# First expert layer of a mixture as three products of rounded halves, with its first operand split by ScalarE and GpSimd

### What is the reference?

```python
def _moe(tokens, router_w, w1, b1, w2, b2):          # 8 experts, 64 -> 64 -> 64, two per token
    logits = tokens @ router_w.T
    rw, re = jax.lax.top_k(jax.nn.softmax(logits), 2)
    rw = rw / jnp.maximum(rw.sum(-1, keepdims=True), 1e-12)
    combine = zeros((N, E)).at[arange(N)[:, None], re].set(rw)
    out = tokens
    for e in range(8):
        h = gelu(tokens @ w1[e] + b1[e], approximate=False)
        out = out + combine[:, e:e + 1] * (h @ w2[e] + b2[e])
    return out

h = h + L0_attn(_layernorm(h))
h = h + _moe(_layernorm(h), ...)      # the stage of the change
h = h + L1_attn(_layernorm(h))        # retention
h = h + L1_ffn(_layernorm(h), ...)    # second mixture
```

### Which lines change?

The weights `fw1` are split once, by GpSimd, into a rounded part `fw1H` and a rest `fw1L`. For each group ScalarE copies `ztm` into a rounded `ztmH` (`round_z`), and GpSimd takes the rest `ztmL` (`low_z`). `hidden` then forms three float32r products for each half of the rows instead of one in fp32, and the first unit of each group waits for `low_z` of its group. `round_z` of the next group stands in ScalarE's program in the third of four rounds of a group, ahead of `evac_out`; that of group 0 follows the end of the attention. `low_z` of group 0 stands in GpSimd's program between the norms of groups 9 and 10. Besides, the counting semaphores of chained VectorE instructions are merged into one, with the same waits.

```diff
+        fw1H = sb("fw1H", [P, E * D], F32R)
+        fw1L = sb("fw1L", [P, E * D], F32R)
...
+                ztmH = sb("ztmH", [P, 2, 2, TW], F32R, experts)
+                ztmL = sb("ztmL", [P, 2, 2, TW], F32R, experts)
...
-            link = chain(v, ph + "ln_v", g, 3)
+            link = chain(v, "dve_step")
...
             if ph == "m":
                 p.wait_ge(S("mz_ready"), g + 1)
-                p.sem_inc(S("mz_written"), 1)
...
                 if late(g, 1) or u >= 2:
                     pe.wait_ge(S("mh_act"), U * g + u - 1)
-                for h in range(2):
-                    mm = pe.matmul(ps[:, 2 * (u % 2) + h, 0:TW], fw1[half[h], P * e:P * e + P], ztm[half[h], par, c, :], start=True, stop=True)
+                if u == 0:
+                    pe.wait_ge(S("mzl_ready"), g + 1)
+                for n, (w, z) in enumerate(((fw1H, ztmH), (fw1L, ztmH), (fw1H, ztmL))):
+                    for h in range(2):
+                        mm = pe.matmul(ps[:, 2 * (u % 2) + h, 0:TW], w[half[h], P * e:P * e + P], z[half[h], par, c, :], start=(n == 0), stop=(n == 2))
                 mm.then_inc(S("mh_mm"), 1)
...
+            link(p.tensor_copy(fw1H[:, :], fw1[:, :]))
+            p.tensor_tensor(fw1L[:, :], fw1[:, :], fw1H[:, :].bitcast(F32), ALU.subtract)
...
+        def round_z(s, g, par):
+            if late(g, 2):
+                s.wait_ge(S("mh_mm"), 8 * (g - 1))
+            s.wait_ge(S("mzt_ready"), 2 * g + 2)
+            s.activation(ztmH[:, par, :, :], ztm[:, par, :, :], ACT.Copy).then_inc(S("mzh_ready"), 1)
...
             s.wait_ge(S("attn_free"), 1)
+            round_z(s, 0, 0)
...
+                    if k == 2 and ahead is not None:
+                        round_z(s, ahead, 1 - par)
...
             for g in range(NG):
+                if g == NG - 1:
+                    low_z(p, 0, 0)
                 moe_center_p(p, "m", g, g % 2)
                 moe_norm_p(p, "m", g, g % 2)
...
+        def low_z(p, g, par):
+            p.wait_ge(S("mzh_ready"), g + 1)
+            p.tensor_tensor(ztmL[:, par, :, :], ztm[:, par, :, :], ztmH[:, par, :, :].bitcast(F32), ALU.subtract).then_inc(S("mzl_ready"), 1)
...
             def step(g, par, ahead, far):
+                if ph == "m" and ahead is not None:
+                    low_z(p, ahead, 1 - par)
```

More of the change, by code:

```diff
@@ L370, in ln_var_v @@
             v.wait_ge(S(ph + "sq_ready"), g + 1)
-            link = chain(v, ph + "ln_v", g, 3, start=2)
+            link = chain(v, "dve_step")
             link(v.tensor_reduce(three(ln_var[:, par]), four(sq[:, par]), X, ALU.add))
@@ L398, in next_norms_v, with chain @@
             yield
-        def chain(eng, name, g, per, start=0):
-            k = [start]
+        stepped = dict(dve_step=0, pool_step=0)
+        def chain(eng, name):
             def link(ins):
-                k[0] += 1
+                stepped[name] += 1
                 ins.then_inc(S(name), 1)
-                eng.wait_ge(S(name), g * per + k[0])
+                eng.wait_ge(S(name), stepped[name])
             return link
@@ L425, in moe_sum_v @@
         def moe_sum_v(v, ph, g, par):
-            link = chain(v, ph + "sum_v", g, 1)
+            link = chain(v, "dve_step")
             link(v.tensor_reduce(three(ln_sum[:, par]), grp(g), X, ALU.add))
@@ L433, in moe_var_v @@
             v.wait_ge(S(ph + "sq_ready"), g + 1)
-            link = chain(v, ph + "var_v", g, 1)
+            link = chain(v, "dve_step")
             link(v.tensor_reduce(three(ln_var[:, par]), four(sq[:, par]), X, ALU.add))
@@ L908, in top_two @@
         def top_two(v, ph, g):
-            link = chain(v, ph + "top_v", g, 11)
+            link = chain(v, "dve_step")
             v.wait_ge(S(ph + "lg_ready"), g + 1)
@@ L938, in weights @@
         def weights(v, ph, g):
-            link = chain(v, ph + "wgt_v", g, 4 if ph == "m" else 2)
+            link = chain(v, "dve_step")
             v.wait_ge(S(ph + "tanh_ready"), g + 1)
@@ L1587, in _ @@
         def _(v):
-            once = link = chain(v, "v_once", 0, 0)
+            once = link = chain(v, "dve_step")
             v.memset(ones[:, :], 1.0).then_inc(S("v_set"), 1)
@@ L1734, in _ @@
             p.tensor_tensor(tx["m"][:, 5:6], tx["m"][:, 4:5], nhalf[:, 0:1], ALU.pow).then_inc(S("root_ready"), 1)
-            once = link = chain(p, "p_once", 0, 0)
+            once = link = chain(p, "pool_step")
             attn_p(p)
```

### What did one profiled run look like?

One profiled execution on the slowest core, in us unless ns is written; L12 is line 12 of the kernel. 1 busy time (PEld: TensorE's weight loads), 2 busy tenths in 40 slices (PEclk: granted clock), 3 DMA queues, 4 the chain that ended last, 5 costly groups with the idle time before them and its releaser, 6 DMA issues. The chain is left out here.

```text
span 1173.0 us, 15217 instructions
## 1 busy us (share of the span) xinstructions
PE 1033.6 (88%) x5807; PEld 594.4 (51%) x5807; DVE 719.0 (61%) x1313; ACT 430.1 (37%) x640; POOL 251.1 (21%) x172
## 2 busy tenths in 40 slices
PE   2689967599999979999996899998499999999996
PEld 0234445377776735454443777776244444444442
DVE  1899779634445466767675688887345555555541
ACT  1010035233333344544442223232155555555543
POOL 1000034144434440000001344444111111111100
PEclk9699989799999999999997899999599999999999
DMA  8975030000000000000000000000365544565462
GB/s 183 201 154 122 0 85 1 1 2 1 1 1 1 1 27 1 1 1 1 1 1 0 28 15 27 28 28 1 79 136 113 111 110 110 127 147 110 110 137 64
DMA packets 41976, 66.49 MB, mean 57 GB/s; under 512 B 30608, under 2 KB 32624, under 8 KB 40112
## 3 DMA queue, kind: packets, MB, share of 16 engines
q1 hardware_dynamic: 41408, 64.86, 24.7%
q10 hardware_dynamic: 432, 0.59, 0.2%
q0 software_dynamic: 64, 0.07, 0.0%
HBM read 60.11 MB, written 5.36 MB: 56 GB/s over the span
## 5 line engine op out<-in xcount | busy, mean ns | idle before, releaser
L1273 ACT ACTIVATE hc<-ps 128x768 f32<-128x768 f32 x176 | 133.1, 808 | 142.1 <-PE ps L610 142.1
L416 POOL TENSOR_TENSOR ln_rs<-ln_ve,nhalf 128x12 f32<-128x12 f32 x44 | 101.3, 2303 | 334.9 <-DVE ln_ve L373 227.9
L1030 DVE SCALAR_TENSOR_TENSOR zc<-ztm,cS 128x768 f32<-128x768 f32 x88 | 92.6, 1055 | 98.0 <-DMA cS<-router_weights 64.3
L610 PE MATMUL ps<-zc,gw1x 64*128 64x384 f32 x704 | 138.7, 513 | 9.5 <-DVE zc L1030 9.5
L619 PE MATMUL ps<-hc,gw 128*64 128x384 f32 x704 | 132.7, 499 | 0.0
L979 DVE TENSOR_TENSOR hc<-hact,ps 128x768 f32<-128x768 f32 x88 | 83.9, 953 | 57.5 <-PE ps L547 36.2
L1549 PE MATMUL ps<-ring,ident 128*128 128x512 f32 x224 | 100.0, 608 | 4.6 <-DVE ring L1645 2.5
L842 DVE TENSOR_TENSOR zs<-sig,ps 128x768 f32<-128x768 f32 x44 | 42.0, 954 | 94.5 <-PE ps L314 90.9
L610 PEld LDWEIGHTS ps<-zc,gw1x 64*128 64x128 f32 x704 | 61.1, 187 | 67.8 <-issue 24.1
L1239 ACT ACTIVATE hact<-ps,fb 128x768 f32<-128x768 f32 x88 | 74.5, 897 | 55.3 <-PE ps L537 55.2
L619 PEld LDWEIGHTS ps<-hc,gw 128*64 128x64 f32 x704 | 42.8, 136 | 75.9 <-issue 55.4
(11 more groups left out here) (220 smaller groups left out, 1700.5 us busy)
## 6 DMA issues: line engine op xcount, KB each, us to landing
cS<-router_weights SPq DMA_DIRECT2D x88, 384.0 KB, 8.7
rows<-in_x_rows_dram SPq DMA_DIRECT2D x24, 528.0 KB, 11.5
tabc<-in_tables_dram SPq DMA_DIRECT2D x11, 384.0 KB, 3.0
out_dram<-hid SPq DMA_DIRECT2D x8, 384.0 KB, 11.1
xch<-in_x_dram SPq DMA_DIRECT2D x2, 1024.0 KB, 10.3
lnbuf<-in_x_dram SPq DMA_DIRECT2D x2, 1024.0 KB, 21.6
wdyn<-dynamic_weights SPq DMA_DIRECT2D x8, 144.0 KB, 3.2
out_dram<-hid SPq DMA_DIRECT2D x4, 256.0 KB, 3.7
```

The lines of the kernel that those rows point to most:

```text
L416: p.tensor_tensor(ln_rs[:, par], ln_ve[:, par], nhalf[:, :], ALU.pow).then_inc(S(ph + "rs_ready"), 1)
L610: mm = pe.matmul(ps[:, 2 * (u % 2) + h, 0:TW], gw1x[half[h], P * e:P * e + P], zc[half[h], k, :], start=True, stop=True)
L1030: v.scalar_tensor_tensor(zc[:, k:k + 2, :], ztm[:, par, q // 4, :].unsqueeze(1).to_broadcast([P, 2, TW]), 1.0, cS[:, q // 4, e:e + 2, :], ...
L1273: s.activation(hc[:, u % 4], ps[:, b:b + 2, 0:TW], ACT.Relu).then_inc(S("xh_act"), 1)
```

### What were the times without the change?

| | of before |
|---|---|
| time, median of 3 runs | 1175.29 us |
| span of the profiled execution | 1173.0 us |
| TensorE busy over the span | 1033.6 us (88%) |
| VectorE, ScalarE, GpSimd busy | 719.0, 430.1, 251.1 us |
| first `hidden` of the first mixture starts | 415.58 us |
| TensorE busy in 540 to 570 us and 570 to 600 us, of 30 us each | 28.39 and 28.61 us |
| VectorE, ScalarE, GpSimd busy in 570 to 600 us | 19.19, 14.88, 0.00 us |
| granted TensorE clock in 540 to 600 us | 1.00 |

### What was predicted before the run?

The prediction took the 1.55 us loop from spread through VectorE's product to the next spread as the bound. It summed 8.5 (late start) + 0.5 (clock) - 1 (earlier Gelu) = 8 us, so 1175.3 becomes 1183 us, range 1174 to 1189.

### Faster or slower?

The kernel now needs 1.9% more time.

The changed kernel took 1197.41 us, the median of four runs (1189.87 to 1201.61), against 1175.16 us of the kernel before: a ratio of 1.0187, with a 95% interval of 1.0153 to 1.0221. It is slower by 22 us; whether by more than 2% the interval leaves open. The ratio compares fast executions: one of the kernel before, at 1198.36 us, was slow and does not count in it. The profiled execution took 1193.38 us, with a span of 1191.6 us against 1173.0, so the trace can account for 18.6 us of it.

The account below looks back on a forecast made before the run.

Parts of the forecast that it names:

- Cheaper hidden products would bring hardly anything: TensorE's hidden products: 9 to 13 us less TensorE time becomes a wait for VectorE; 1 us of gain allowed.
- The first group would start 8.5 us late: Stage start: TensorE's first hidden product waits for GpSimd's rest of group 0, until near 424.1 instead of 415.58 us.
- The clock would stay low a little longer, 0.5 us: Stage start: TensorE's longer idle time may keep its clock low a little longer, costing 0.5 us.
- GpSimd is idle later in the stage, so its subtraction costs zero: Later groups of the stage: GpSimd is idle there, so its added work was priced at zero.
- ScalarE's rounding fills idle time: Once a group, ahead of the output copy: ScalarE's rounding fills idle time and costs zero.

### Why was the prediction wrong: the late start was priced right, the subtraction not at all and the clock too low?

The forecast was 1183 us, slower by 8 us, in a range of 1174 to 1189 us. The direction was right. The measured time is 1197.4 us, 22 us slower (ratio 1.0187, interval 1.0153 to 1.0221), nearly three times as much and outside the range.

The main cause of the measured outcome is GpSimd's part of the split, in two ways. At the start of the stage TensorE waits 9.57 us for it, which is worth 8.9 us. In every group behind, GpSimd's subtraction of 1.83 us holds up a VectorE comparison of 96 elements a row that reads two SBUF operands (1.16 us instead of 0.26), VectorE's product for TensorE comes later by as much, and the group grows from 19.08 to 19.97 us; over nine groups that is 8.1 us. With nothing changed but the moment of the subtraction, the groups were back at 19.06 to 19.09 us and the kernel took 1184.6 us; with the subtraction of the first group moved ahead of a norm as well, it took 1178.9 us, 1.0034 of the time before.

Step by step:

- **Cheaper hidden products would bring hardly anything (1 us allowed).** Right. The argument was that spread, VectorE's product and the next spread make a loop of 1.55 us on two shared banks. The distance was 1.55 us before and after. With the subtraction left out in most groups, a group with float32r products took 19.08 us, the same as with fp32 before. With the fp32 products put back and all else kept, a group took 20.09 us instead of 19.97, at most 1.3 us in the whole stage, and the VectorE comparison was held 0.11 us longer there. What TensorE saves became a wait for VectorE. Only a small part of the wait in the trace is of that kind: ahead of the spreads TensorE sat idle for 12.4 us before and for 24.9 us in the changed kernel, and for 14.9 us when only the moment of the subtraction was changed. So some 10 us of the added idle time come from VectorE being held, and 2.5 us from the cheaper products.
- **The first group would start 8.5 us late.** Right, at 8.9 us. The order of GpSimd's program gave it: the rest of group 0 could not start before the norm of group 9 was done. That operation took 1.80 us and not the 1.48 of the centring used for its price.
- **The clock would stay low a little longer, 0.5 us.** The second step that failed: far too small. In the profiled execution it cost 4.9 us. The granted clock was at half, 1.2 GHz, from about 418 to 431 us, again from about 442 to 452, and once more from 486 to 490, in a middle group. Ahead of the second fall the norm of group 10, the subtraction for group 1 and VectorE's router steps came together (three router steps of 0.17, 0.17 and 0.26 us took 1.43, 1.12 and 1.75 us), and TensorE was busy for only 0.08 us between 441 and 442. With TensorE kept busy by 26 spare products during the first wait, the clock stayed at 1.00 in all three places, and first group and the next two were 2.6 and 2.3 us shorter. That the later falls follow from the first is not shown: in that run TensorE idled behind the first group as well (0.44 us busy between 444 and 447), and the clock stayed up.
- **GpSimd is idle later in the stage, so its subtraction costs zero.** This is the step that failed most: it cost 8.1 us. The row for 570 to 600 us, a middle stretch of the stage, did show GpSimd with 0.00 us of 30, and so the work was taken as free. Whether an idle engine's work is free depends also on what it does to its neighbour: VectorE runs many short two-input instructions on SBUF exactly then, and the critical loop goes through VectorE. The prediction had itself just named VectorE as the limit of the stage, and should have asked next what the change does to VectorE.
- **ScalarE's rounding fills idle time.** Right. It takes 0.84 us once a group, ahead of the output copy, and the groups in which only GpSimd's subtraction was left out or moved were as short as before.

In the trace the terms add up to the last router copy of the stage: 8.87 (wait) - 0.95 (attention ended earlier) + 8.07 (blocked VectorE) + 4.88 (clock) = 20.87 us, against 19.55 us by which that copy came later. The difference of 1.3 us is the first group: with the clock kept up it took 22.16 us and before 23.50, where the clock was at half for some 3 us too. Behind the last copy the stage ended 2.8 us sooner (25.91 us to the next stage's first copy instead of 28.72), and the later stages took 1.9 us more; neither is explained by a run.

What stays open: two of four executions of the changed kernel took 1201.5 us, 8 us more than the profiled one, at a mean granted clock of 0.939 to 0.941 instead of 0.947. More places of fallen clock would explain it, but those executions have no trace.

The Trainium skill, "TensorE: Matmul & The Clock Gate", section "HAM oscillation — how this bites in real kernels", describes how waits for data let the clock fall, so that the next work starts at the lower level; the traces with and without the spare products agree, as their 0.50 and 1.00 in the same stretch show.

### What carries over to other kernels?

An engine with empty slices is not free for new work. If GpSimd gets an operation on SBUF, look at what VectorE executes beside it: two-operand instructions on SBUF were held until its end here, and so was a scalar operation of 12 elements a row with one input (1.76 us instead of 0.17); a reduction and instructions with one operand in PSUM were not. Moving the same operation to a moment 4.7 us later took the cost of 0.90 us a group away. Before a wait for another engine is put ahead of a stage's first matmul, read in what order that engine comes to it, and count the half-speed clock behind the wait as well as the wait.

### What did the runs show of the hardware?

- A VectorE comparison of 128x96 took 0.26 us alone and 1.16 to 1.27 us when it met a GpSimd subtraction of 1.8 us; it ended 0.1 us behind GpSimd. A scalar operation of 128x12 with one input took 0.17 us alone, and 1.76 us when it began 0.07 us after the start of such a subtraction; a reduction of 128x96 took 0.25 us in either case. A VectorE addition of 128x384 with one operand in PSUM took 0.55 us in either case.
- GpSimd's subtraction of 128x768 with a float32r output took 1.80 to 1.83 us, a centring of the same size in fp32 1.47 us. The type need not be the reason: an fp32 addition of two full tensors of that size took 1.80 to 1.86 us, and the centring has a small second operand.
- Half-row float32r products of 384 columns followed each other by 0.18 us at the upper clock and by 0.32 us at the lower.
- Behind a wait of TensorE of 9.6 us the half clock lasted some 8 us more in one trace, though TensorE was mostly busy again (2.50 of 3 us between 423 and 426), some 16 us in two others and some 3 us in a fourth.
